# FFN halves of a macaron block: first residual of a step placed directly behind the low part of H, and the second token block's bias, norm and turn reordered

## What was changed

In every block but the first, the addition of output tile 0 (step 2) moves from the end of DVE's step to directly behind the low part of H. In block 0, DVE takes the fourth tile's statistics of block 1 inside step 0 instead of ahead of it; the norm of block 1 goes from steps 0 to 3 to steps 2 to 5, its turn and the statistics of block 2 go two steps later, and the weight splits of ffn1 go to other steps. GpSimd adds the bias to block 1 ahead of that block's deviation instead of behind it, as soon as the block is loaded.

```diff
--- before.py
+++ after.py
@@ -160,7 +160,8 @@
     O_AT = (2, 3, 5, 6)
     SQUARES_AT = (7, 8, 9, 10)
     NORM_AT = 11
-    SECOND_NORM_AT, SECOND_STATS_AT, SECOND_TURN_AT = 0, (4, 5, 6, 7), (5, 6, 8, 9)
+    RESIDUAL_FIRST_AT = 2
+    SECOND_NORM_AT, SECOND_STATS_AT, SECOND_TURN_AT = 2, (6, 7, 8, 9), (7, 8, 10, 11)
     P_BEFORE = 13
     SQ = 32
     ALL, HALVES = slice(0, TOK), (slice(0, TOK // 2), slice(TOK // 2, TOK))
@@ -213,7 +214,7 @@
         split_here = beside is not None
         FIRST_PARTS = 3
 
-        OWN_AT = [(0, 0), (0, 2), (0, 3), (0, 5), (0, 7), (0, 9), (0, 11)]
+        OWN_AT = [(0, 0), (0, 1), (0, 4), (0, 6), (0, 8), (0, 10), (0, 13)]
         BESIDE_AT = [(1, 0), (1, 3), (1, 12), (NB - 2, 0), (NB - 2, 3), (NB - 2, 9), (NB - 2, 12),
                      (NB - 1, 1), (NB - 1, 3), (NB - 1, 6), (NB - 1, 8), (NB - 1, 10), (NB - 1, 12)]
         beside_from = staging.first_of(beside) if split_here else None
@@ -305,14 +306,16 @@
             def with_bias(n, first=False):
                 if not first:
                     pool.wait_ge(y_done, (n + -1).count(TILES))
+                elif n.offset:
+                    pool.wait_ge(loaded[n.parity], (n.turn() + n.parity) * 16)
                 for j in range(TILES):
                     nc.gpsimd.tensor_tensor(xb[:, n.parity, j], x_slot[n.parity][:, j], b2_half[:, :], ALU.add)\
                         .then_inc(xb_done, 1)
 
             pool.wait_ge(xn_done, TILES)
             with_bias(At(0, 0), first=True)
+            with_bias(At(0, 1), first=True)
             deviation(At(0, 1))
-            with_bias(At(0, 1), first=True)
             deviation(At(0, 2))
             with pool.Fori(0, NB // 2 - 2) as pair:
                 for u in (2, 3):
@@ -438,7 +441,6 @@
                 if split_here:
                     staging.low(dve, 2)
                 next_statistics(n, 2)
-                next_statistics(n, 3)
 
             def next_statistics(n, j):
                 tile_stats(n + 1, j)
@@ -454,6 +456,10 @@
                     dve.wait_ge(h_hi_done, n.count(FT, j + 1))
                     nc.vector.tensor_tensor(h_lo[:, j % RING], h_bank[j % RING][:, :], as_f32(h_hi[:, j % RING]), ALU.subtract)\
                         .then_inc(h_lo_done, 1)
+                    if not first and j == RESIDUAL_FIRST_AT:
+                        residual(n + -1, O_AT.index(j))
+                    if number == 0 and j == 0:
+                        next_statistics(n, TILES - 1)
                     if moments_of is not None:
                         tile_moments(moments_of)
                     if stats_ahead and j in stats_at:
@@ -468,7 +474,7 @@
                         turn(n + 1, SQUARES_AT.index(j - 2))
                     if stats_ahead and 0 <= j - NORM_AT < TILES:
                         tile_norm(n + 2, None if number is None else number + 2, j - NORM_AT)
-                    if not first and j in O_AT:
+                    if not first and j in O_AT and j != RESIDUAL_FIRST_AT:
                         residual(n + -1, O_AT.index(j))
                     if split_here and (number, j) in OWN_AT:
                         staging.low(dve, FIRST_PARTS + OWN_AT.index((number, j)))
```

## The computation

```python
x = x + 0.5 * ffn(layernorm(x), U1, V1, b1, U2, V2, b2)     # ffn1
x = x + mlstm(layernorm(x), Wq, Wk, Wv, Wog, Wi, bi, Wf, bf, ln_w, ln_b, Wout)
x = x + 0.5 * ffn(layernorm(x), U1, V1, b1, U2, V2, b2)     # ffn2

def ffn(x, U1, V1, b1, U2, V2, b2):
    P = x @ U1                    # [tokens, 512] @ [512, 128]
    H = gelu_tanh(P @ V1 + b1)    # [tokens, 128] @ [128, 2048]
    Q = H @ U2                    # [tokens, 2048] @ [2048, 128]
    return Q @ V2 + b2            # [tokens, 128] @ [128, 512]
```

## Baseline

| what | before |
|---|---|
| time, median of 3 runs | 2034.9 us (2034.71 to 2036.9) |
| time of the profiled execution | 2036.78 us, span 2035.0 us |
| PE busy | 1980.6 us (97%) |
| DVE busy | 1678.0 us (82%) |
| ACT busy | 1229.3 us (60%) |
| POOL busy | 585.2 us (29%) |
| ffn1 | about 0 to 490 us of the span |
| ffn2 | about 1565 to 2035 us of the span |

### Profiler output for the unedited kernel

One profiled execution on the slowest core, in us unless ns is written; L12 is line 12 of the kernel. 1 busy time (PEld: TensorE's weight loads), 2 busy tenths in 40 slices (PEclk: granted clock), 3 DMA queues, 4 the chain that ended last, 5 costly groups with the idle time before them and its releaser, 6 DMA issues. The chain is left out here.

```text
span 2035.0 us, 36748 instructions
## 1 busy us (share of the span) xinstructions
PE 1980.6 (97%) x11520; PEld 1681.7 (83%) x11520; DVE 1678.0 (82%) x3301; ACT 1229.3 (60%) x2444; POOL 585.2 (29%) x655
## 2 busy tenths in 40 slices
PE   6999999997999999999999999999997999999998
PEld 4788888886988888888988888888885777777777
DVE  7888888875888888888888888888887888888875
ACT  5878888784544444453544444444543877778776
POOL 3212222201242424242433434242423221222210
PEclk9999999999999999999999999999997999999999
DMA  4544444444555565656464655656563244444431
GB/s 165 119 104 122 115 115 122 103 112 142 160 168 179 151 186 155 183 159 178 151 176 153 172 169 156 185 153 184 157 188 112 83 104 104 116 113 121 103 83 63
DMA packets 339136, 284.00 MB, mean 140 GB/s; under 512 B 246960, under 2 KB 255680, under 8 KB 327184
## 3 DMA queue, kind: packets, MB, share of 16 engines
q1 hardware_dynamic: 333584, 273.55, 47.7%
q10 hardware_dynamic: 5328, 9.52, 1.5%
q0 software_dynamic: 176, 0.34, 0.0%
HBM read 169.83 MB, written 84.15 MB: 125 GB/s over the span
## 5 line engine op out<-in xcount | busy, mean ns | idle before, releaser
L455 DVE TENSOR_TENSOR ffn_h_lo<-ffn_hb,ffn_h_hi 128x512 fp32r<-128x512 f32 x512 | 351.1, 686 | 87.8 <-ACT ffn_h_hi L360 76.1
L356 ACT ACTIVATE ffn_hb<-ffn_hb,w_b 128x512 f32<-128x512 f32 x512 | 336.7, 658 | 70.1 <-PE ffn_hb L496 60.5
L360 ACT ACTIVATE ffn_h_hi<-ffn_hb 128x512 fp32r<-128x512 f32 x512 | 307.0, 600 | 16.2
L897 ACT ACTIVATE cell_wt<-cell_wt,cell_cols 128x128 f32<-128x128 f32 x512 | 159.5, 392 | 27.3 <-DVE cell_wt L1070 27.3
L301 POOL TENSOR_TENSOR ffn_veps<-ffn_mv,ln_eps 128x4 f32<-128x4 f32 x30 | 6.1, 204 | 581.7 <-DVE ffn_mv L385 581.7
L802 POOL TENSOR_TENSOR cell_state_bd<-cell_state,w_head_mask 128x260 f32<-128x260 f32 x126 | 76.8, 631 | 294.3 <-DVE cell_state L1109 261.8
L1264 PE MATMUL cell_wb<-vo_hi,cell_xt_hi 128*128 128x512 f32 x384 | 158.0, 412 | 0.8 <-ACT cell_og L877 0.7
L1266 PE MATMUL cell_wb<-vo_lo,cell_xt_hi 128*128 128x512 f32 x384 | 150.9, 393 | 0.0
L1265 PE MATMUL cell_wb<-vo_hi,cell_xt_lo 128*128 128x512 f32 x384 | 150.0, 391 | 0.0
L1264 PE MATMUL cell_wb<-cell_xt_hi,qk_hi 128*128 128x256 f32 x512 | 143.0, 279 | 0.0
L1266 PE MATMUL cell_wb<-cell_xt_lo,qk_hi 128*128 128x256 f32 x512 | 142.7, 279 | 0.0
(11 more groups left out here) (198 smaller groups left out, 5860.9 us busy)
## 6 DMA issues: line engine op xcount, KB each, us to landing
cell_d_wide<-cell_d_scratch SPq DMA_DIRECT2D x32, 1024.0 KB, 5.3
ffn_moved<-ffn_xn SPq DMA_DIRECT2D x448, 64.0 KB, 2.3
cell_k_stack<-cell_k_scratch SPq DMA_DIRECT2D x96, 256.0 KB, 6.0
cell_q_stack<-cell_q_scratch SPq DMA_DIRECT2D x96, 256.0 KB, 8.2
x_after_ffn<-out_buffer SPq DMA_DIRECT2D x16, 1024.0 KB, 3.8
x_first<-x_after_ffn SPq DMA_DIRECT2D x32, 512.0 KB, 9.2
out_buffer<-x_after_ffn SPq DMA_DIRECT2D x32, 512.0 KB, 4.1
cell_q_scratch<-cell_q_parts SPq DMA_DIRECT2D x32, 512.0 KB, 2.8
```

The source lines that it names most:

```text
L356: nc.scalar.activation(bank[:, :], bank[:, :], ACT.Gelu_apprx_tanh, bias=b1[:, j:j + 1]).then_inc(gelu_done, 1)
L360: nc.scalar.activation(h_hi[:, j % RING], bank[:, :], ACT.Copy).then_inc(h_hi_done, 1)
L455: nc.vector.tensor_tensor(h_lo[:, j % RING], h_bank[j % RING][:, :], as_f32(h_hi[:, j % RING]), ALU.subtract)\
L897: last = nc.scalar.activation(wt[:, g, j, c], wt[:, g, j, c], ACT.Exp, bias=cols[:, n.parity, c, r:r + 1])
```

## Forecast, written ahead of the run

PE was taken to set the pace in the long stretches, with DVE holding it up in block 0 of each half. 0.3 + 2.7 + 1.9 = 4.9 us, taken as 4.4, gave 2030.5 us, range 2027.5 to 2034.3.

## On the chip

Change in run time: -0.32%.

The changed kernel takes 2028.4 us (median of 7, 2026.9 to 2031.47) against 2034.9 us before (median of 7): 6.5 us less. The ratio is 0.9968, with a 95% interval of [0.9956, 0.9980]. The profiled execution took 2030.85 us, with a span of 2029.0 us against 2035.0.

The account below looks back on a forecast made before the run.

Parts of the forecast that it names:

- 0.3 us for the long stretches: Long stretches of both halves: moving the first residual shortens nothing PE waits for, so about 0.3 us in all.
- 2.7 for block 0 of ffn1: Block 0 of ffn1: earlier bias and no norm ahead of the split of V1 win 2.7 us net.
- 1.9 for block 0 of ffn2: Block 0 of ffn2: two more steps of products ahead of the turn cover nearly all its waits, 1.9 us.
- 0.5 given back: Later in block 0, DVE, nearly as busy as PE, may give some back: 4.9 us becomes 4.4 us.
- 2.2 for the earlier split: Block 0 of ffn1: the split of V1, needed by H of step 4, ends about 2.2 us earlier.
- 1.3 for the slow clock: Block 0 of ffn1: the slow matmuls behind PE's gap of 2.64 us cost about another 1.3 us.
- 1 for a new wait: Block 0 of ffn1: block 1's turn still needs the fourth norm, a new wait of about 1 us.
- The way to a slower kernel: Block 0: early bias slows the first H, and the turn delays block 2's norm and P; 2039.5 us, slower chance 0.06.

## Afterwards

### Why the prediction was right, and where its steps missed

The forecast was 2030.5 us, 4.4 us less than before, within 2027.5 to 2034.3. Measured was 2028.4 us, 6.5 us less (ratio 0.9968 [0.9956, 0.9980]). Direction and range held. The forecast was 0.3 us for the long stretches, 2.7 for block 0 of ffn1 and 1.9 for block 0 of ffn2, less 0.5 given back. The 2.7 doesn't follow from its own parts: 2.2 for the earlier split and 1.3 for the slow clock, less 1 for a new wait, make 2.5. The first term missed a mechanism, the third gave a reason that the runs refute, and the fourth did not come. Part of the match is luck: in the long stretches ffn2 gained 2.95 us and ffn1 lost 1.31, neither foreseen, so that the error there stayed at 1.3 us.

**The main cause: GpSimd's bias for block 1 no longer runs beside VectorE's norms and weight splits inside block 0's steps.** With that swap of two lines alone the kernel took 2030.48 us against 2034.68, 4.2 us less (ratio 0.9982 [0.9972, 0.9992]), of which 3.6 us can be followed in block 0 of the two halves. With everything but that swap it took 2033.49 us (0.9991 [0.9981, 1.0000]), and the contention merely moved: a weight split took 1.76 us in place of 0.68, TensorE stood 2.46 us before the turn, and its granted clock fell to 0.76. The Trainium skill, "SBUF — State Buffer", section "SBUF: two separate sides", describes the port pair that VectorE and GpSimd share as an exclusive lock held for a whole instruction. The trace agrees with its consequence: beside the bias the norm takes 0.90 to 1.49 us and the split 1.75, against 0.54 and 0.68 alone, while the subtraction for the low part of H, which reads one operand from PSUM, stays at 0.68 to 0.69. That the port pair is what they wait for is not shown by a run here; that the bias beside them makes them long is.

**ffn1's block 0: expected 2.7 us, measured 2.98.** The steps were that the split would come about 2.2 us sooner, that the slow clock behind the gap would go, and that the turn would wait about 1 us anew. Measured: TensorE's wait for the split went from 2.64 to 0.36 us, the clock stayed at 1.00 (2.4 GHz) where it had been 0.77, and the new wait before the turn (the transposes of block 1 on TensorE) was 0.73 us. Of the 2.98 us, 0.14 lie ahead of the first product of H, where the lengths vary from execution to execution; 2.84 are the change's. Swapping the bias alone gave 1.84 of these, and the later steps with the rest 1.00 more, but only once the bias is out of the way: without the swap they gave 0.22.

**ffn2's block 0: expected 1.9 us, measured 2.20 (2.08 from the first product of H on), for another reason than the one given.** The prediction let two more steps of products ahead of the turn cover the loss. But the norms that the turn needs moved by the same two steps: with everything but the swap the wait before the turn was 1.29 us, as it had been 1.28, and 0.49 us was saved. The swap alone saved 1.73 of the 2.08 us. With the norms at 0.54 us the wait before the turn fell to 0.18 us at its old place.

**The step that failed: "moving the first residual there shortens nothing that PE waits for", 0.3 us in all.** TensorE did wait, in every steady block of both halves. The third output product reuses the bank that the first residual reads, and its weight load waited 5.1 us for it in 13 blocks of ffn2 and 6.8 us in 12 blocks of ffn1. The prediction read TensorE's busy time, 360 of 360 us, as a sign that it could go no faster. The Trainium skill, "Perfetto Trace Analysis", section "Identifying the Most-Contended Engine", says that matmul busy time is no good measure of how close TensorE is to its limit, since matmuls are pipelined; the trace agrees, as the same stretch was 360.00 us busy before with 1538 matmuls and after with 1551. With the residual moved alone, ffn2's steady blocks went from 28.21 to 27.97 us, 2.9 us over 14 blocks.

**Why so little of it was left: in ffn1 the wait that was removed came back as two.** With the residual moved alone, ffn1's steady blocks became longer, 27.69 to 27.77 us. TensorE now reaches the products of Q for steps 11 and 12 sooner than VectorE has the low part of H, for VectorE carries transposes, the splits of them and norms in the steps around them. One wait, which cost 0.41 us a block (the output product's first two matmuls start 0.53 and 0.34 us after the ones ahead of them, in place of 0.23), was traded for two that cost 0.25 to 0.28 us each. Putting VectorE's norm of a later block one step later brought one of the two down to 0.16 us, which costs nothing, and the kernel took 2024.28 us against 2035.49, with ffn1's blocks at 27.54 us and ffn2's unchanged. So the residual's move is worth 1.0 us net by the medians (2033.72 against 2034.68, not resolved by the interval [0.9988, 1.0007]) and 1.9 us by the lengths of blocks 1 to 14.

**The part that was to be given back later in block 0, 0.5 us, did not come**: in its last steps TensorE waits 0.40 us for a split of the transpose, where it had waited 0.37. The way to a slower kernel that the prediction named, the early bias holding up the first product of H, did not occur either. Beside the bias the two early weight splits did take 1.22 and 1.25 us in place of 0.68, but the first product of H waited 1.50 us both before and after. With the swap alone one of these splits took 1.61 us and TensorE's wait for the low part of the first H grew from 0.15 to 0.71 us; the changed kernel, which moves one tile's statistics out of that place, hasn't this wait.

### What to carry to other kernels

Before calling a stretch bound by TensorE, look at what its weight loads wait for, and compare the distance between matmul starts with the smallest one in the trace: a wait of some tenths of a microsecond in every block hides in a full busy column. Place GpSimd's work by what VectorE does beside it, not by when its result is needed: one swap in GpSimd's order was worth 4.2 us here, and moving VectorE's work instead only moved the collision. When a producer and its consumer are moved by the same distance, the wait between them stays. When a short wait is removed from a loop, check where the engine ahead meets the next slow producer, as one wait can come back as two.

### What the runs showed of the hardware that was not expected

- The cost of a late weight load isn't its wait. A load that waited 0.16 us cost TensorE nothing, and one that waited 0.43 us cost 0.28 us. Of these, 0.11 fell on the next matmul, which started 0.34 us after the one ahead of it in place of 0.23: its own load had started 0.11 us behind that matmul (159.00 against 158.89 us), where undisturbed the two start together (157.89 us).
- The granted clock fell below 1.00 behind TensorE's waits of 2.64 us (0.77) and 2.46 us (0.76), and stayed at 1.00 in those stretches where the waits were 0.36 to 0.96 us, and behind a wait of 1.50 us (24 to 28 us, before and after). The lower figures are means over 4 us in which the clock was at each of its two levels. The gap of 2.64 us was followed by six matmuls that took 2.72 us from start to start (30.52 to 33.24 us), where six take 1.4 us at full clock. Behind the same wait of 2.64 us in the kernel with the residual alone, nine took 3.75 us (30.95 to 34.70 us), where nine take 2.1. So a wait can cost half as much again as it shows, and not always the same.
- Matmuls of the same shape stand on average 0.227 us apart in ffn1 and 0.233 in ffn2 where no wait comes between, at the same granted clock, in every kernel measured. No experiment was made on this, and its cause is open. It fits that VectorE keeps up in ffn2, where TensorE is slower, and not in ffn1.
